# All eight token groups of the dense expert computed ahead of the gathered experts

## The edit

Two constants change. `IN_ROUTING` goes from 6 to 8 and `TAIL` becomes empty, so that groups 6 and 7 of the dense expert, which were started behind experts 1 and 2 and finished within experts 2 and 3, join the other six ahead of expert 0. VectorE adds four dense groups behind each of experts 0 and 1 instead of three, and none later.

```diff
-IN_ROUTING = 6
+IN_ROUTING = 8
...
             return FC * IN_ROUTING + 2 * FC * e + FC * sum(e > k for k in TAIL)
 
-        TAIL = {1: IN_ROUTING, 2: IN_ROUTING + 1}
+        TAIL = {}
```

## What the kernel has to compute

```python
scores = softmax(xt @ Wr)                 # xt: 4096 x 128, Wr: 128 x 8
G, idx = top_k(scores.T, 1024)            # for each expert its 1024 tokens
X_in = xt[idx]
h = gelu(einsum('ekd,edh->ekh', X_in, W1) + b1[:, None, :])      # 128 -> 512
X_e = einsum('ekh,ehd->ekd', h, W2) + b2[:, None, :]             # 512 -> 128
out = zeros.at[idx.reshape(-1)].add((G[..., None] * X_e).reshape(-1, 128))
x = layernorm(x + out)
```

## The kernel as it stood

| | us |
|---|---|
| median of 3 runs | 608.32 (606.83 to 610.32) |
| the profiled execution | 609.96 |
| its span in the profile | 608.1 |
| PE busy | 549.8 (90%) |
| DVE busy | 417.4 (69%) |
| ACT busy | 338.7 (56%) |
| POOL busy | 262.4 (43%) |

### Profiler output for the unedited kernel

How to read it: one execution, slowest core, us unless ns; L and a number is a source line. 1 busy time by engine, 2 the same in 40 slices (tenths; PEclk the granted TensorE clock), 3 DMA queues, 4 the chain that set the end, 5 groups by cost and what they waited for, 6 DMA issues and landing times.

```text
span 608.1 us, 11122 instructions
## 1 busy us (share of the span) xinstructions
PE 549.8 (90%) x3553; PEld 441.2 (73%) x3553; DVE 417.4 (69%) x996; ACT 338.7 (56%) x713; POOL 262.4 (43%) x328
## 2 busy tenths in 40 slices
PE   7999999999999999999999897998999999999400
PEld 6868888898888888888988686566676575668200
DVE  3576866787687678667876764688949845657773
ACT  3458777777867777777767531443343435442133
POOL 2122432524242344325242412000777777777673
PEclk8799999999999999999999998798999999999855
DMA  5024342232234113422321402910222443565552
GB/s 205 29 50 117 113 121 61 90 105 95 44 103 135 41 62 111 120 56 91 100 75 45 144 10 74 300 24 2 52 58 78 164 120 121 188 189 185 183 190 86
DMA packets 62008, 62.90 MB, mean 103 GB/s; under 512 B 11794, under 2 KB 48915, under 8 KB 61716
## 3 DMA queue, kind: packets, MB, share of 16 engines
q1 hardware_dynamic: 57952, 54.84, 29.7%
q0 software_dynamic: 3584, 7.58, 4.4%
q10 hardware_dynamic: 436, 0.03, 0.0%
HBM read 36.33 MB, written 26.08 MB: 103 GB/s over the span
## 4 chain that ended last, share of the span: by engine, by line
PE 79%; DVE 10%; ACT 3%; issue 2%; DMA 2%; POOL 1%; SPq 0%; POOLq 0%; ACTq 0%; DVEq 0%
PE PS L1530 17%; PE PS L1560 11%; PE PS L1582 10%; PE PS L1841 7%; PE PS L1863 7%; PE PS L1570 5%; PE PS L1750 4%; PE PS L1760 4%; PE PS L1620 2%; DVE pc L1343 2%; PE PS L1598 1%; PE PS L1611 1%; PE PS L1627 1%; PE PS L1513 1%; DMA wheadsT<-in_W_K 1%
## 5 line engine op out<-in xcount | busy, mean ns | idle before, releaser
L740 POOL TENSOR_TENSOR pn<-pc,crcp 128x1024 f32<-128x1024 f32 x64 | 78.6, 1248 | 148.6 <-DVE crcp L1139 148.6
L1017 ACT ACTIVATE shared<-PS,b1T 128x512 f32<-128x512 f32 x88 | 60.5, 687 | 83.7 <-PE PS L1750 47.5
L775 POOL DMA_INDIRECT shared<-table,idx x56 | 54.3, 970 | 66.9 <-DVE idx L1350 50.5
L1560 PE MATMUL PS<-shared,x1T 128*128 128x512 f32 (+1 forms) x192 | 72.7, 515 | 1.0 <-ACT x1T L886 1.0
L1125 DVE TENSOR_REDUCE cmax<-PS 128x16 f32<-128x1232 f32 x32 | 46.1, 1442 | 34.1 <-PE PS L1560 33.5
L785 POOL DMA_INDIRECT spread<-pn,idx x56 | 61.1, 1091 | 17.2 <-issue 15.9
L844 ACT ACTIVATE shared<-PS 128x308 f32<-128x308 f32 x120 | 47.9, 443 | 29.9 <-PE PS L1530 29.8
L1136 DVE TENSOR_REDUCE csum<-pc 128x16 f32<-128x1232 f32 x32 | 45.9, 1433 | 21.3 <-ACT pc L856 21.3
L1560 PEld LDWEIGHTS PS<-shared,x1T 128*128 128x128 f32 x192 | 35.0, 190 | 33.2 <-issue 32.1
L1841 PE MATMUL PS<-pT,w 128*128 128x512 f32 x112 | 53.6, 611 | 3.3 <-ACT pT L1012 3.3
L1863 PEld LDWEIGHTS PS<-w,shared 128*128 128x128 f32 x448 | 51.7, 192 | 3.6 <-issue 3.1
(11 more groups left out here) (196 smaller groups left out, 1241.4 us busy)
## 6 DMA issues: line engine op xcount, KB each, us to landing
spread<-zeros SPq DMA_DIRECT2D x112, 128.0 KB, 1.8
shared<-spread SPq DMA_DIRECT2D x56, 256.0 KB, 4.1
xboth<-in_x SPq DMA_DIRECT2D x16, 256.0 KB, 2.6
w<-in_W SPq DMA_DIRECT2D x2, 1792.0 KB, 9.2
rest<-stage SPq DMA_DIRECT2D x56, 52.0 KB
table<-x SPq DMA_DIRECT2D x16, 128.0 KB, 1.9
fin<-table SPq DMA_DIRECT2D x1, 2048.0 KB, 17.7
out_x<-fin SPq DMA_DIRECT2D x8, 256.0 KB, 2.0
```

Of the source, the lines that this page charges most:

```text
L740: i = pool.tensor_tensor(pn[:, e, at_pn:at_pn + HEADS * (b - a)].rearrange("p (h k) -> p h k", h=HEADS), pc[:, e, :].rearrange("p (h k) -> ...
L775: pool.indirect_dma_start(xg[:, e % 3, h, :], None, table, bass.IndirectOffsetOnAxis(ap=idx[:, e, h:h + 1], axis=0)).then_inc(gathered[e % ...
L1017: act.activation(hid[:, c, 512 * h:512 * h + 512], PS[:, HID_BANKS[k % len(HID_BANKS)], :], ACT.Gelu, bias=b1T[:, bias:bias + 1]).then_inc ...
L1560: i = pe.matmul(PS[:, n, 0:b - a], x1T[:, e, :], A[:, 2 * A_SLOT[phase] + e, a:b], start=True, stop=True)
```

## Forecast, written ahead of the run

The prediction took GpSimd's fixed stream of gathers and scatters as the bound: 608.3 us before plus a 13.2 us stand gives 621.5 us, range 618.5 to 623.5, with TensorE's vanished waits not counting.

## Timing with the edit

New time over old: 1.023, so slower.

The changed kernel takes 621.04 us (median of 10 runs, 619.85 to 625.53) against 607.58 us (10 runs) for the kernel before: ratio 1.023, 95% interval 1.0194 to 1.0265. The medians lie 13.5 us apart, and the interval of the ratio stands for 11.8 to 16.1 us. The span of the profiled run is 619.0 us (before 608.1). The times of either kernel fall into two groups whose medians lie some 4 us apart, and group against group the loss is 14.1 us (606.75 to 620.88) and 15.1 us (610.32 to 625.41), so 13.5 us is, if anything, a little too small.

A forecast was written before the change was run, and what follows sets the result against it.

The forecast's parts named there:

- this unbroken stream: Expert stage, GpSimd: 112 indirect transfers in fixed order, one every 1.25 to 1.3 us without slack, set the end.
- slack: Between list 2 and its first gather: about 1.1 of the 14.3 us delay was said to cost nothing.
- A stand of 13.2 us: GpSimd after the gathers of list 1: nothing to issue for some 13.2 us, added whole to 608.3 us.
- The pitch of 1.25 to 1.3 us: GpSimd's transfers in the expert stage: one follows another at this spacing, 112 issues unchanged after the stand.
- The step that was incomplete: GpSimd after list 1: expert 2's list comes about 14.3 us later; expert 0's scatter waits behind gather 2 in order.
- The step that was too smooth: After the stand: GpSimd again back to back with nothing to catch up; TensorE merely waits for gathered rows; no added time.
- the microsecond or two that the prediction had left open: GpSimd issues stretched by other traffic, up to 1.5 us each, may fall differently: a microsecond or two either way.
- The gain on TensorE: Two 1.26 us waits for ScalarE's copy vanish, about 2.5 us; 605.8 us if TensorE set the end; faster given 0.03.

## Review

### Why the time came out as forecast, and which step was incomplete

**What bounds the stage.** In the stage of the experts GpSimd issues 112 indirect transfers in a fixed order: gathers that fetch the rows of an expert's tokens, by a list that TensorE makes, and scatters that store its results. The prediction held that not TensorE, though 90% busy, but this unbroken stream sets the end. The runs bear that out. With the two dense groups computed nowhere, 14.4 us of matmuls fewer, the kernel took 608.66 us beside 607.02 us before, no difference that can be measured. With the kernel before left as it is but the gathers for expert 2 held back on GpSimd, so that they waited 13.47 us, it took 619.4 us.

What the prediction left out is how close TensorE was. In the kernel before it was busy for 117.3 of the 120 us from 440 to 560 us, and the results for the scatter at 568.57 us were there only 0.3 us before it started. So GpSimd's stream and TensorE ended nearly level there. Less work on TensorE gained nothing; that fewer or shorter transfers alone would gain something is not shown.

**The main cause.** The change makes that stream stand still for 13.59 us, from 441.6 to 455.2 us in the trace, and the stream, which has next to no other waits that it could shorten, can't catch up; the kernel is 13.5 us slower. TensorE starts expert 0 two dense groups later, about 14.2 us, and everything GpSimd needs next comes out of expert 0's stretch of TensorE's program. Of the delay about 1 us was slack and the rest is paid: with one group moved instead of two the wait was 6.58 us and the kernel took 613.46 us, 6.4 us more than before. Behind experts 1 and 2, where the groups sat before, they cost nothing that the run without them shows.

The Trainium skill, "DMA: Bandwidth & Descriptors", section "SWDGE vs HWDGE vs iDMA", says that a transfer issued by GpSimd has its descriptors computed by software on that engine. No run here shows the descriptors; the trace shows that the records of these transfers never overlap on GpSimd, mostly one every 1.25 to 1.3 us, about 0.95 us of it the record.

**The sum.** A stand of 13.2 us was forecast, 13.3 us beyond the usual gap was measured; 621.5 us against 621.04 us. That the total came so close is in part luck. From the first gather to the end of the profiled span the loss was 14.6 us, as the stream waited once more (0.8 us) and some issues took longer (1.1 us), and the forecast started from 608.3 us, 0.7 us above the later median of 607.58 us.

Two readings behind the sum were off without changing it. The pitch of 1.25 to 1.3 us is that of transfers that aren't stretched: the scatters' records last 1.09 us on average, and the 96 transfers from expert 2's first gather on start 1.35 us apart on average in the kernel before, (573.70 - 445.68) / 95. And it is these 96, not 112, that run behind the stand, as 16 gathers were issued ahead of it.

**The step that was incomplete: what holds the stream.** The prediction named the list of expert 2 as what comes late, and the stalled scatter of expert 0 only as work that stands behind the gathers of expert 2 in GpSimd's order. In fact there are two gates, and the second is nearly as late: expert 0's first results were there only 1.5 us before the first scatter could take them. With expert 2's list made early on TensorE and both dense groups still ahead of expert 0, its gathers ran on time, and the stream then stood 13.80 us ahead of the first scatter, waiting for expert 0's results; the kernel took 621.33 us. Whoever had read the prediction's step as a recipe and moved the list would have gained nothing. What holds the stream is that TensorE starts expert 0 as a whole late: both the list and the results come out of that stretch.

**The step that was too smooth: back to back afterwards.** The prediction had the stream run back to back again behind the stand, and let TensorE "merely" wait for gathered rows, with nothing following from it. TensorE waited 4.31 and 3.76 us ahead of the second half of its last expert, and from 564 to 574 us the granted clock was 0.50. The second layer that followed, which takes 3.7 us in most places of this stage, took 6.33 us. So the last results came late and the stream waited 1.08 us once more near its end, 0.8 us beyond the usual gap, and its issues took 1.1 us longer. Together that is inside the microsecond or two that the prediction had left open.

**The gain on TensorE.** Two waits of 1.26 us for ScalarE's copy of the transposed rows were to vanish, and they did: TensorE's idle time ahead of the gathered experts' first layer fell from 3.3 to 0.8 us. It bought nothing, as the end hung on GpSimd's stream; four waits of 0.77 us for VectorE came in their place, behind the four dense additions that now stand ahead of the one-hot matrices from which the lists are made.

### What to carry to other kernels

The engine with the highest busy share needn't be the bound, and neither need be the one without gaps: before the change both TensorE and GpSimd's stream ran almost without a wait. Take work off the one engine and hold up the other, and see which of the two moves the time. Of any reordering ask whether a stream without waits will start later or stop. Work is free where it doesn't delay that stream, so keep it out of the stretch in which the stream's first inputs are made. And when a stall is pinned on one late input, look at the next instruction in the order too: if it is fed from the same late stretch, mending the first input only moves the stall.

### What the runs showed of the hardware

- **TensorE's clock after short waits.** In the changed kernel TensorE waited for the last rows from 560.0 to 568.5 us with one transpose in between. The granted clock was still 1.00 from 560 to 564 us, then 0.50, that is 1.2 of 2.4 GHz, until about 574 us, and the 32 matmul records of the second layer took 6.33 us instead of 3.73. Busy time of each engine with its records, the granted clock, the share of the DMA engines and GB/s in two stretches after:

```profile
564.00:568.00 4.00, 0.47 (x1) 0.18 (x1) 1.32 (x2) 0.00 (x0) 3.11 (x3) 0.50 0.94 273
568.00:570.00 2.00, 1.47 (x7) 1.47 (x8) 0.93 (x2) 0.60 (x1) 1.67 (x2) 0.50 1.06 399
```

  The kernel with the two groups left out shows the same: a wait of 3.57 us, a granted clock of 0.50 from 556 to 562 us, and 5.82 us for that layer. Less expected: in the changed kernel TensorE had only two waits of 0.77 us ahead of expert 1's second layer, with eight 16-column matmuls after each, and from 482 to 484 us the granted clock was 0.52; that layer took 5.38 us. The same pair of waits ahead of expert 2's second layer was followed by 0.51 from 504 to 506 us and 5.44 us. GpSimd's stream had no wait behind either.

- **An issue is stretched now and then.** Most transfers occupy GpSimd for 0.94 to 1.01 us, some for 1.2 to 1.5 us. In the changed kernel five scatters in a row from 469.06 us took 1.40, 1.47, 1.48, 1.47 and 1.21 us while VectorE added dense groups (468.9 to 476.1 us); under the same additions for expert 1 some scatters took 0.97 us and others 1.48 us. Over the runs the sum of all 112 records lay between 112.8 and 117.2 us, a spread of 4 us in this stream. What picks the stretched ones was not tried.

- **The start of the kernel varies.** In three of the profiles here the first gather came at 421.5 to 422.4 us, with a granted clock of 1.00 over the first 50 us, and in the other three at 425.3 to 426.8 us, with 0.86 to 0.90. TensorE's program up to the first gather is the same in all of them, and it is why traces are compared here from there. The three late ones happen to be the kernels with six groups ahead of expert 0, but the kernel before alone varies as much: its 19 runs took 604.87 to 613.17 us, with mean granted clocks from 0.966 down to 0.948. What makes a start late was not tried.
